# Zeroing only the unfilled rows of an expert gather buffer by sixteen scatters, in place of nine block stores

**Trace summary.** One profiled execution on the slowest core, in us unless ns is written; L12 is line 12 of the kernel. 1 busy time (PEld: TensorE's weight loads), 2 busy tenths in 40 slices (PEclk: granted clock), 3 DMA queues, 4 the chain that ended last, 5 costly groups with the idle time before them and its releaser, 6 DMA issues. The chain is left out here.

```text
span 1733.6 us, 37703 instructions
## 1 busy us (share of the span) xinstructions
PE 1473.4 (85%) x12116; PEld 1306.1 (75%) x12116; DVE 1137.5 (66%) x2983; ACT 791.0 (46%) x1631; POOL 790.3 (46%) x915
## 2 busy tenths in 40 slices
PE   2529999999999996999994448882899999996999
PEld 2527777777777764999994446771899999996999
DVE  6357666666666662767664965551788888884777
ACT  3404555555555554666562435551444444441222
POOL 5133555555555552555553107775244444442110
PEclk9999999999999997999997559996899999998999
DMA  5974444434434423888883722221766676642231
GB/s 170 239 193 142 126 123 125 119 121 133 120 118 126 121 57 109 250 250 250 249 252 116 228 98 84 85 86 49 249 216 218 218 216 213 214 147 90 82 86 60
DMA packets 168491, 266.39 MB, mean 154 GB/s; under 512 B 20784, under 2 KB 123696, under 8 KB 168400
## 3 DMA queue, kind: packets, MB, share of 16 engines
q1 hardware_dynamic: 142528, 198.19, 38.6%
q0 software_dynamic: 25872, 67.05, 12.4%
HBM read 164.07 MB, written 74.87 MB: 138 GB/s over the span
## 5 line engine op out<-in xcount | busy, mean ns | idle before, releaser
L774 POOL DMA_INDIRECT rows_out<-experts_y,experts_target x282 | 289.6, 1027 | 332.4 <-DVE experts_y L726 181.1
L1184 DVE TENSOR_REDUCE att_maxima<-att_bank_s 128x2 f32<-128x512 f32 (+1 forms) x384 | 257.8, 688 | 155.2 <-PE att_bank_s L939 151.6
L803 POOL DMA_INDIRECT rows_in<-xn,routing_slot x256 | 246.9, 964 | 114.5 <-issue 64.1
L595 PE MATMUL experts_y_ps<-experts_pack,experts_hT 128*128 128x128 f32 x2256 | 274.6, 275 | 0.0
L595 PEld LDWEIGHTS experts_y_ps<-experts_pack,experts_hT 128*128 128x128 f32 x2256 | 264.3, 192 | 0.0
L584 PE MATMUL experts_hid_ps<-experts_x_high,experts_w_high 128*128 128x256 f32 x844 | 251.5, 298 | 0.0
L1127 ACT ACTIVATE att_probs_a<-att_bank_t 128x512 f32<-128x512 f32 x256 | 152.7, 598 | 194.4 <-PE att_bank_t L968 194.3
L584 PE MATMUL experts_hid_ps<-experts_x_low,experts_w_high 128*128 128x256 f32 x844 | 239.5, 284 | 0.0
L584 PE MATMUL experts_hid_ps<-experts_x_high,experts_w_low 128*128 128x256 f32 x844 | 239.5, 284 | 0.0
L936 PE MATMUL att_bank_s<-k_stack,q_member 96*128 96x256 f32 x1024 | 202.0, 301 | 9.6 <-DMA q_member<-stacks 9.2
L968 PE MATMUL att_bank_t<-q_member,k_stack 98*128 98x512 f32 x384 | 184.5, 483 | 1.7 <-ACT att_probs_a L1127 1.1
(11 more groups left out here) (174 smaller groups left out, 2895.7 us busy)
## 6 DMA issues: line engine op xcount, KB each, us to landing
experts_pack<-in_packs SPq DMA_DIRECT2D x70, 768.0 KB
experts_pack<-in_packs SPq DMA_DIRECT2D x71, 578.0 KB
experts_tok<-rows_in SPq DMA_DIRECT2D x141, 132.0 KB
stacks<-att_parts SPq DMA_DIRECT2D x64, 256.0 KB
k_stack<-stacks SPq DMA_DIRECT2D x32, 384.0 KB
q_member<-stacks SPq DMA_DIRECT2D x128, 96.0 KB
rows_in<-zero POOLq DMA_DIRECT2D x9, 1056.0 KB, 14.0
xn<-route_xn_now SPq DMA_DIRECT2D x16, 512.0 KB, 4.2
```

Of the source, the lines that this page charges most:

```text
L595: last = nc.tensor.matmul(y_ps[j % 2][:, s, :], hT[j % 2][:, c, s * P:(s + 1) * P], wp(j)[:, o + c * D:o + (c + 1) * D], start=(c == 0), s ...
L774: nc.gpsimd.indirect_dma_start(rows_out, at, y[j % NY][:, s, :], None).then_inc(y_out[j % NY], 16)
L803: nc.gpsimd.indirect_dma_start(rows, at, xn[:, t, :], None).then_inc(scattered, 16)
L1184: nc.vector.reduce_max(maxima[s % 2][:, t, members[0]:members[-1] + 1, g], bank_s[u % 3][:].rearrange("p (m k) -> p m k", m=len(members)), ...
```

**Old kernel.**

| | before |
|---|---|
| median of 3 runs | 1735.1 us (1734.06 to 1735.2) |
| profiled execution, own time | 1735.23 us |
| its span | 1733.6 us, 37703 instructions |
| busy PE / DVE / ACT / POOL | 85% / 66% / 46% / 46% of the span |
| mean granted TensorE clock | 0.944 |
| DMA over the span | 154 GB/s |
| scatter of 128 rows to `rows_in` (GpSimd) | x256 in both layers, mean 964 ns |
| store of zeros to `rows_in` (GpSimd's queue) | x9, 1056 KB each, median 14.0 us to landing |

**Computes.**

```python
x = L0_attn_encodings                       # (32, 256, 128)
xn = _layernorm(x)
x = x + _L0_attn_ref(xn, ...) + _L0_ffn_ref(xn, ...)   # causal, 16 heads; top 2 of 8 experts
xn = _layernorm(x)
x = x + _L1_attn_ref(xn, ...) + _L1_ffn_ref(xn, ...)   # one head; top 2 of 7 experts + a shared one

def _L0_ffn_ref(x, Wg, W1, b1, W2, b2):
    logits = jnp.einsum('nd,ed->ne', xf, Wg)
    top_logits, top_idx = jax.lax.top_k(logits, 2)
    top_w = jax.nn.softmax(top_logits, axis=-1)
    ...
    return jnp.sum(selected * top_w[:, :, None], axis=1)
```

**Change tried.**

`PADS` is 18432 / 128 - 128 = 16 tiles, that is 2,048 rows. VectorE computes `pad_slot`, the numbers of the slots that no token fills, in eight more instructions in the ranking of the first layer. `scatter` takes tiles from 64 times 2 on as rows of `zero` to these slots, and the steps 32 to 35 of the attention carry four of them each. The nine stores of zeros, their semaphore and the first scatter's wait for it are gone.

```diff
 def norm_and_route(...)
+        counted, pads = (sb(n, [P, E]) for n in ("counted", "pads"))
+        number, after, gap = (sb(n, shape) if pad_slot else None for n, shape in
+                              (("number", [P, PADS]), ("after", [P, PADS, E]), ("gap", [P, PADS])))
...
             chained(nc.vector.tensor_tensor(starts[:], ends[:], padded[:], ALU.subtract))
+            if pad_slot:
+                counts = upto[:, TILES - 1, :]
+                chained(nc.vector.tensor_tensor_scan(counted[:], const[:, C_ONE:C_ONE + E], counts, 0.0, ALU.mult, ALU.add))
+                chained(nc.vector.tensor_tensor(pads[:], ends[:], counted[:], ALU.subtract))
+                chained(nc.vector.tensor_scalar(number[:], const[:, C_TOK:C_TOK + PADS], float(TOP * TOKENS), 1.0 / TOP, ALU.add, ALU.mult))
+                chained(nc.vector.tensor_tensor(after[:], number[:].unsqueeze(2).to_broadcast([P, PADS, E]),
+                                                pads[:].unsqueeze(1).to_broadcast([P, PADS, E]), ALU.is_ge))
+                chained(nc.vector.tensor_tensor(after[:, :, 0:E - 1], after[:, :, 0:E - 1],
+                                                counts[:, 1:E].unsqueeze(1).to_broadcast([P, PADS, E - 1]), ALU.mult))
+                chained(nc.vector.reduce_sum(gap[:], after[:, :, 0:E - 1], AX.X))
+                chained(nc.vector.tensor_scalar(number[:], number[:], counts[:, 0:1], None, ALU.add))
+                chained(nc.vector.tensor_tensor(pad_slot[:], number[:], gap[:], ALU.add))
...
-def scatter_of(nc, xn, rows, routing, scattered, rows_zeroed=None):
+def scatter_of(nc, xn, rows, routing, scattered, pad_slot=None, zero=None):
     def scatter(pool, first, end):
-        if first == 0 and rows_zeroed is not None:
-            pool.wait_ge(*rows_zeroed)
         for n in range(first, end):
             t, k = divmod(n, TOP)
-            at = bass.IndirectOffsetOnAxis(ap=routing.slot[k][:, t:t + 1], axis=0)
-            nc.gpsimd.indirect_dma_start(rows, at, xn[:, t, :], None).then_inc(scattered, 16)
+            row, slot = (xn[:, t, :], routing.slot[k][:, t:t + 1]) if t < TILES else (zero[:], pad_slot[:, n - TOP * TILES:n - TOP * TILES + 1])
+            at = bass.IndirectOffsetOnAxis(ap=slot, axis=0)
+            nc.gpsimd.indirect_dma_start(rows, at, row, None).then_inc(scattered, 16)
     def wait_for_all(pool):
-        pool.wait_ge(scattered, 16 * TOP * TILES)
+        pool.wait_ge(scattered, 16 * (TOP * TILES + (PADS if pad_slot is not None else 0)))
...
             for t in range(LAST):
                 c, d, e = t - 2, t - 3, t - 4
                 keep_causal(d, 1, 3)
-                if live(t): scatter(pool, 4 * t, 4 * t + 1)
+                if t < BATCH + PADS // 4: scatter(pool, 4 * t, 4 * t + 1)
                 keep_causal(d, 2, 2)
                 keep_causal(d, 2, 3)
-                if live(t): scatter(pool, 4 * t + 1, 4 * t + 2)
+                if t < BATCH + PADS // 4: scatter(pool, 4 * t + 1, 4 * t + 2)
                 keep_causal(d, 3, 2)
                 keep_causal(d, 3, 3)
                 if live(e): add_out(e)
-                if live(t): scatter(pool, 4 * t + 2, 4 * t + 3)
+                if t < BATCH + PADS // 4: scatter(pool, 4 * t + 2, 4 * t + 3)
                 keep_causal(c, 0, 2)
                 keep_causal(c, 0, 3)
-                if live(t): scatter(pool, 4 * t + 3, 4 * t + 4)
+                if t < BATCH + PADS // 4: scatter(pool, 4 * t + 3, 4 * t + 4)
                 keep_causal(c, 1, 2)
             scattered_all(pool)
...
                 pool.wait_ge(zero_set, 1)
-                for n, r in enumerate(range(0, ROWS, ZEROED)):
-                    pool.wait_ge(groups_ready, min(n + 1, all_groups))
-                    pool.dma_start(rows_in[r:r + ZEROED, :].rearrange("(p t) d -> p t d", p=P),
-                                   zero[:].unsqueeze(1).to_broadcast([P, ZEROED // P, ROW])).then_inc(rows_zeroed, 16)
```

More of the change, by code:

```diff
@@ L39 @@
 TAGS = (1, 1 + 2 ** 15)
-ZEROED = 16 * P
+PADS = ROWS // P - TOP * TILES
 NEG = -1.0e30
@@ L157, in norm_and_route @@
 def norm_and_route(nc, layer, x, xn, xnT, const, const_bf, gateT, routing, size, background,
-                   x_in=None, tag=0, const_loaded=None, const_bf_set=None, results=None):
+                   x_in=None, tag=0, const_loaded=None, const_bf_set=None, results=None, pad_slot=None):
     E = routing.experts
@@ L1486, in program @@
         routing0 = Routing(ctx, nc, "routing0", E0, NT0)
-        const_in, const_bf_set, zero_set, rows_zeroed = (
-            ctx.enter_context(nc.semaphore(n)) for n in ("const_in", "const_bf_set", "zero_set", "rows_zeroed"))
+        const_in, const_bf_set, zero_set = (
+            ctx.enter_context(nc.semaphore(n)) for n in ("const_in", "const_bf_set", "zero_set"))
         att_in, scattered = ([ctx.enter_context(nc.semaphore(f"{n}{l}")) for l in range(2)] for n in ("att_in", "scattered"))
@@ L1505, in program @@
             zero = layer.enter_context(nc.sbuf_tensor("zero", [P, ROW], F32))
+            pad_slot = layer.enter_context(nc.sbuf_tensor("pad_slot", [P, PADS], I32))
             q_member = [layer.enter_context(nc.sbuf_tensor(f"q_member{i}", [P, HM, HG, SEQ], F32R)) for i in range(QUERIES)]
@@ L1524, in prepare @@
                 pool.wait_ge(zero_set, 1)
-                for n, r in enumerate(range(0, ROWS, ZEROED)):
-                    pool.wait_ge(groups_ready, min(n + 1, all_groups))
-                    pool.dma_start(rows_in[r:r + ZEROED, :].rearrange("(p t) d -> p t d", p=P),
-                                   zero[:].unsqueeze(1).to_broadcast([P, ZEROED // P, ROW])).then_inc(rows_zeroed, 16)
             norm_and_route(nc, "route0", x, xn, xnT, const, const_bf, gates[0], routing0, 8, prepare, x_in=x_in, tag=TAGS[0],
-                           const_loaded=const_loaded, const_bf_set=const_bf_set)
-            causal_attention(nc, x, xnT, const, const_bf, *parts, stacks, q_member, k_stack, members_zeroed, routing0, *scatter_of(nc, xn, rows_in, routing0, scattered[0], (rows_zeroed, 16 * (ROWS // ZEROED))))
+                           const_loaded=const_loaded, const_bf_set=const_bf_set, pad_slot=pad_slot)
+            causal_attention(nc, x, xnT, const, const_bf, *parts, stacks, q_member, k_stack, members_zeroed, routing0, *scatter_of(nc, xn, rows_in, routing0, scattered[0], pad_slot, zero))
         expert_tiles(nc, "experts0", NT0, const, packs0, False, True, rows_in, rows_out, routing0, slots=slots[0, :, :],
```

**Effect.** New time over old: 0.9918, so faster.

| | before | after |
|---|---|---|
| median of 3 runs | 1735.1 us (1734.06 to 1735.2) | 1720.55 us (1719.3 to 1721.67) |
| ratio to before | | 0.9918, 95% interval 0.9895 to 0.994 |
| span of the profiled execution | 1733.6 us | 1718.9 us |
| mean granted TensorE clock | 0.944 | 0.943 |
| written to HBM | 74.87 MB | 66.22 MB |

The account below looks back on a forecast made before the run. The prediction took the first layer's chain before the attention as the bound, with ScalarE stalled behind zero stores: 1735.1 - 22.1 + 2.0 + 0.5 + 4.5 = 1720.0 us, range 1714 to 1727.

Parts of the forecast that it names:

- Removing the zeros gives back 22.1 us: First layer's normalising, ahead of the attention: without the zero stores, two square-root steps take 4.75 us each, not 31.6 us together.
- What lies behind the last square root keeps its length: First layer before the attention: everything behind the square root at 79.73 us is compute and stays as long.
- Eight more instructions in the ranking cost 2.0 us: First layer's ranking on VectorE: eight chained instructions of 0.17 to some 0.29 us, 0.03 us between them, +2.0 us.
- The scatters between the masks cost 0.5 us: Last four attention steps on GpSimd: most new scatters fit the 1.1 to 2.3 us gaps between mask pairs; +0.5 us allowed.
- The last two scatters cost 4.5 us: End of the attention: two scatters behind the last addition to x, 2.5 us plus some 2 us to land, delay the experts.
- The later stages are shifted, not altered: From the first expert tile on: stages should start at another time but not change; no term in the sum.
- The feared case: Normalising and tail: xn and xnT stores alone fill DMA, tail loses a GpSimd step, clock falls longer; about 1740 us; slower 0.03.

**Why the prediction was right, and which of its steps missed.**

The main cause of the 14.6 us is that the zero stores no longer share the DMA engines with the stores of xn. ScalarE had stood 20.84 us for one such store. With nine stores of the same bytes put back, into a buffer that nobody reads, ScalarE waited 21.1 us again and the kernel took 1741.22 us; with nine stores of a sixteenth of the bytes at the same places it took 1721.08 us, 0.9927 of the kernel before on the same chip, where the changed kernel had 0.9918. Neither the number of issues nor the waits matter, the bulk of the stores does.

How a store of 512 KB came to take 28.2 us, the one that ScalarE stood for, is in the packets. From 57 to 72 us, GpSimd's queue got 746 packets through and SyncE's 748, but those of GpSimd's queue were 4.0 KB each against 0.5 KB, so the zeros had 88.4% of the engines' time. The Trainium skill, page "DMA: Bandwidth & Descriptors", section "Queues, rings and completion order", says that each DMA engine alternates between the queues that have work, a whole packet at a time; the equal packet counts of these 15 us agree with it. The four us from 49 to 53 do not show such turns: the store had been issued at 48.34 us, yet its queue moved no packet and GpSimd's moved 238. Why is open. That taking turns in packets of unequal size is what stretches the store is read from these counts; no run changed the size of the packets alone. The store that is held up need have nothing to do with the bulk transfer: with the nine stores going to a buffer that nothing reads, the wait was the same.

Step by step:

- *Removing the zeros gives back 22.1 us.* The mechanism was right, and the size was too large by 1.8 us. The last copy of the logits came 20.32 us earlier. The term put two steps from one square root to the next at 4.75 us each, where they took 5.95 and 4.75 us: ScalarE waited 1.76 us for VectorE in the first. In the kernel before it had waited there too, 2.38 us, so that the step took 6.58 us (48.12 to 54.70 us). One step was read and used twice, and the trace of before showed that the next was longer. The stall alone, 20.84 us, would have been the better term: the last square root came 20.66 us earlier.
- *What lies behind the last square root keeps its length.* Nearly right up to the end of the ranking (from the last square root to the last copy of the logits 14.13 us in place of 13.79), wrong at the barrier behind it, which the sum left out. In the kernel before, GpSimd reached the attention only 11.20 us after its last store of zeros, at 113.62 us, when VectorE had been done for 2.0 us; that last store took 12.0 us to land. Now the barrier follows the ranking within 0.8 us, 1.52 us less. With all nine stores issued behind the eighth group, the same end of the block came 11.28 us after the last issue and 32.2 us after VectorE was done, and the kernel took 1743.11 us. That run shows how large this term can be: the normalising was 20 us faster in it, and the whole kernel slower than before.
- *Eight more instructions in the ranking cost 2.0 us.* Measured 2.05 us. A straight line between a row with 8 and one with 512 elements gave 0.29 us for 128, and 0.29 was measured; one with a per-partition operand took 0.23 rather than 0.17 us.
- *The scatters between the masks cost 0.5 us.* They cost nothing that the traces show, and the attention grew for other reasons. From the addition to x ahead of the last four steps to the last one, it took 46.14 us with these scatters between the masks (in the kernel with the nine small stores put back) and 46.13 us with all sixteen moved to the full steps. Yet up to its last addition the attention took 2.33 us more in the changed kernel. Of this, 1.23 us lie ahead of its first addition (64.97 against 63.74 us), where the kernel with the small stores, which has the same attention, took 63.58 us: this part differs from one execution to the next. Some 0.9 us are spread over the 27 full steps between additions, 16.55 us each in place of 16.515; the changed kernel and its three variants (nine stores put back, large or small, and the scatters moved) all have this, wherever the scatters stand, and its cause stays open. The last 0.2 us (46.81 against 46.60 us) go with TensorE's granted clock in the last 6 us, on the mean 0.78 of full speed against 0.81, between its two levels of 1.2 and 2.4 GHz, with TensorE busy for 3.1 and 3.0 us of the six; where it was 0.98 or more there, in three runs, the kernels took 46.1 us. The sum had no term for any of these.
- *The last two scatters cost 4.5 us.* Measured 5.17 us more from the last addition to the experts' first load: the two scatters held GpSimd for 2.4 us, and from there to the load it took 5.38 us where it had taken 2.60 us behind the addition, 2.8 us more and not 2. With them out of the tail, this load came 3.9 us closer to the addition, and the kernel took 1716.82 us against the 1721.08 us of one that has them there and ran on the same chip. 1.3 us of the longer end stay even so, and why is open.
- *The later stages are shifted, not altered.* Nearly: they took 2.41 us less (1060.41 to 1058.00 us). The changed kernel and its three variants had 1058.0 to 1058.5 us here, the one with all nine stores behind the eighth group, which has the old ranking, 1059.15 us. With one trace of each it is not shown how much of the 2.4 us comes with the new code and how much varies from one execution to the next.

That the sum landed within 0.6 us of the measured time is in part luck, as the misses cancel: 1.8 us too much gain and 2.5 us too little cost stand against 1.5 us at the barrier and 2.4 us in the later stages, gains that it did not have. The main term, the removed stall, was no luck.

The feared case, that the stores of xn and xnT fill the DMA engines by themselves, was answered by the share of 0.58 between 60 and 65 us. Its other half, a granted clock that stays low for longer, did not come either: the mean was 0.943 against 0.944.

**What to carry to other kernels.**

When an engine waits many times the usual for a transfer, look at what else the DMA engines carry in that stretch, and compare packets and bytes of the queues: beside a bulk transfer off the path, with packets of 4 KB, stores with packets of 0.5 KB took 26.3 us in place of 3.6. Take the gain from the wait itself, 20.84 us here, and not from the best step near it. Moving such a bulk transfer to where the DMA engines seem idle does not help if the engine that issues it must end the same block: all nine stores behind the eighth group gave 1743.11 us. Work set behind a stage's last instruction, even two scatters of 1 us, costs its time to land before the barrier: 5.2 us more here from the last addition to the next stage, of which 3.9 went away when the scatters stood in the middle of the stage.

**What the runs showed of the hardware that was not expected.**

- GpSimd took seven stores of 1,056 KB in 8 us and then stood 33.72 us at the issue of the eighth, with no wait in the program. In the kernel before it stood 13.35 us at the eighth too, though only the sixth and the seventh were still on their way. There the seventh was issued at 85.71 us and took 14.0 us to land, and the eighth went out at 100.17 us, 0.5 us behind that. Nine stores of 66 KB met no such hold. Why it is the eighth is open.
- A block in which GpSimd had issued such stores ended 11.20 and 11.28 us after the last issue, some 0.4 us after the last store had landed, though nothing in the block waited for their semaphore.
- Two queues moved 746 and 748 packets in the same 15 us, with eight times the bytes for one of them; in four us shortly before, one of them moved none.
